# Layer 0's edge pass of a graph network: twelve buffers in place of three and six, sums added ten batches later, scatters in groups of eight

## What was changed

Layer 0's pass gets twelve one-hot buffers, twelve bf16 copies, twelve half-bank PSUM slots and twelve buffers of edge attributes. DVE adds the sum of batch b - 10 after the one-hots of batch b, where it was b - 2. A loop turn of that pass holds twelve batches on every engine; ranges are still read for six at a time. The wait for DVE's progress stands ahead of every eighth scatter, where it stood ahead of each. SP waits for PE and for the dot products before it refills a buffer. Products of batches that span more than 48 columns signal a semaphore of their own. The passes of layers 2 and 3 keep three buffers; in them one register move of each batch goes, and the lag is two as before.

```diff
@@ -981,28 +981,37 @@
             return held[0][2 * (s % UN):2 * (s % UN) + 2]
         return get
 
-    def edge_pass(p, nb, tail, width, part, keys, feats, ready, rstep, ACC, weight=None, count=False, srel=False, un=UN):
-
-
-        acc, mmd, oh, bd, dv, kx = (p.sem(n) for n in ("acc", "mmd", "oh", "bd", "dv", "kx"))
-
-        SELW = [p.tile([128, 3 * width + 128]) for _ in range(3)]
+    def edge_pass(p, nb, tail, width, part, keys, feats, ready, rstep, ACC, weight=None, count=False, srel=False, un=UN,
+                  deep=3, slots=None):
+
+        LAG = deep - 1 if deep <= 3 else deep - 2
+        acc, mmd, mmx, oh, bd, dv, kx = (p.sem(n) for n in ("acc", "mmd", "mmx", "oh", "bd", "dv", "kx"))
+
+        SELW = list(slots or ())
+        SELW += [p.tile([128, 3 * width + 128])[:] for _ in range(deep - len(SELW))]
         SEL = [t[:, 0:4 * width].rearrange("p (r n) -> p r n", r=4) for t in SELW]
         KX, TY = p.tile([128, 4]), p.tile([1, 1])
         if weight is not None:
             wd = p.sem("wd")
         if count:
-            SELB, ohb, rz = p.tile([128, 4, width], BF16), p.sem("ohb"), p.sem("rz")
+            NB_ = deep if deep > 3 else 1
+            SELB, ohb, rz = [p.tile([128, 4, width], BF16) for _ in range(NB_)], p.sem("ohb"), p.sem("rz")
         if srel:
             SF = [p.tile([128, 4]) for _ in range(2)]
             JK = [p.tile([128, 4, 128]) for _ in range(2)]
             sk, sr = p.sem("sk"), p.sem("sr")
-
+        vun = un if deep > 3 else UN
+        assert un % deep == 0 and vun % deep == 0
 
         num = PS[:, 7, 0:width] if not srel else IO[:, 0:width]
 
+        def place(q):
+            if deep <= 3:
+                return PS[:, q, 0:256]
+            return PS[:, q // 2, 256 * (q % 2):256 * (q % 2) + 256]
+
         def sel(e, s, kl):
-            return e.tensor_tensor(SEL[s % 3], num.unsqueeze(1).to_broadcast([128, 4, width]),
+            return e.tensor_tensor(SEL[s % deep], num.unsqueeze(1).to_broadcast([128, 4, width]),
                                    kl.unsqueeze(2).to_broadcast([128, 4, width]), ALU.is_equal)
 
         @p.on("vector")
@@ -1012,21 +1021,25 @@
             if srel:
                 e.memset(SF[0][:], 0.0)
                 e.memset(SF[1][:], 0.0)
+                if deep > 3:
+                    e.nop().then_inc(sr, LAG)
             if not srel:
                 e.tensor_copy(num, IO[:, 0:width])
             for t in SELW:
-                i = e.memset(t[:], 0.0)
+                i = e.memset(t, 0.0)
             link(i)
 
-            nu, na, nk, wp, wq = (reg(e, x_) for x_ in ("nu", "na", "nk", "wp", "wq"))
+            nu, na, nk, nx = (reg(e, x_) for x_ in ("nu", "na", "nk", "nx"))
+            ws = [reg(e, "ws") for _ in range(deep)]
             e.reg_mov(nu, 0)
-            e.reg_mov(na, 3)
+            e.reg_mov(na, deep)
             e.reg_mov(nk, 1)
+            e.reg_mov(nx, 1)
             e.nop().then_inc(kx, 1)
-            e.reg_mov(wp, 0)
-            e.reg_mov(wq, 0)
-            e.nop().then_inc(acc, 3)
-            get = unit_ranges(e, nb, part)
+            for w_ in ws:
+                e.reg_mov(w_, 0)
+            e.nop().then_inc(acc, deep)
+            get = unit_ranges(e, nb, part, vun)
             if count:
                 e.wait_ge(rz, 1)
 
@@ -1034,22 +1047,22 @@
                 ins.then_inc(kx, 1)
                 e.reg_add(nk, nk, 1)
 
-            def accumulate(q, wv, ends=True):
-                n_mm, n_acc = e.snap(nu), e.snap(na)
-                e.wait_ge(mmd, n_mm if ends else n_mm + 2)
+            def add(q, wv):
+                if count:
+
+                    both = AREA[:].rearrange("p (a n) -> p a n", a=3)[:, 0::2, bass.ds(wv, width)]
+                    return e.tensor_tensor(both, both, place(q).rearrange("p (a n) -> p a n", a=2)[:, :, 0:width], ALU.add)
+                return e.tensor_tensor(ACC[:, bass.ds(wv, width)], ACC[:, bass.ds(wv, width)], place(q)[:, 0:width], ALU.add)
+
+            def accumulate(q, wv, done, n_done):
+
+                n_acc = e.snap(na)
+                e.wait_ge(done, n_done)
                 e.wait_ge(acc, n_acc)
-                if count:
-
-                    both = AREA[:].rearrange("p (a n) -> p a n", a=3)[:, 0::2, bass.ds(wv, width)]
-                    i = e.tensor_tensor(both, both, PS[:, q, 0:256].rearrange("p (a n) -> p a n", a=2)[:, :, 0:width], ALU.add)
-                else:
-                    if ends:
-                        e.memset(TY[:], 0.0).then_inc(bd, 1)
-                    i = e.tensor_tensor(ACC[:, bass.ds(wv, width)], ACC[:, bass.ds(wv, width)],
-                                        PS[:, q, 0:width], ALU.add)
-                i.then_inc(acc, 1)
+                if not count and done is mmd and deep <= 3:
+                    e.memset(TY[:], 0.0).then_inc(bd, 1)
+                add(q, wv).then_inc(acc, 1)
                 e.reg_add(na, na, 1)
-                return i
 
             def step(b, s, it, last):
                 lo, hi = get(b, s, it, last)
@@ -1060,15 +1073,16 @@
                     with e.Fori(lo + width, hi, width) as wv:
                         e.wait_ge(kx, e.snap(nk))
                         sel(e, s, KX[:]).then_inc(oh, 1)
-                        e.reg_add(nu, nu, 1)
-                        accumulate(s % 3, wv, False)
+                        e.reg_add(nx, nx, 1)
+                        accumulate(s % deep, wv, mmx, e.snap(nx))
                         linked(e.tensor_scalar(KX[:], KX[:], float(width), None, ALU.subtract))
                 e.end_ifs()
                 sel(e, s, kl).then_inc(oh, 1)
-                e.reg_add(nu, nu, 1)
-                accumulate((s + 1) % 3, e.snap(wq, min_val=0, max_val=NN + 1))
-                e.reg_mov(wq, wp)
-                e.reg_mov(wp, lo)
+                if deep <= 3 or s % 2 == 0:
+                    e.reg_add(nu, nu, 1 if deep <= 3 else 2)
+                q = (s - LAG) % deep
+                accumulate(q, e.snap(ws[q], min_val=0, max_val=NN + 1), mmd, e.snap(nu))
+                e.reg_mov(ws[s % deep], lo)
                 if srel:
                     e.wait_ge(sk, b + 1)
                     e.wait_ge(ready[s], it * rstep + rstep)
@@ -1079,10 +1093,10 @@
                         if r == 0:
                             i.then_inc(bd, 1)
                     i.then_inc(sr, 1)
-            batches(e, nb, step)
-            for q, w_ in (((nb - 2) % 3, wq), ((nb - 1) % 3, wp)):
-                e.reg_add(nu, nu, 1)
-                accumulate(q, e.snap(w_, min_val=0, max_val=NN + 1))
+            batches(e, nb, step, vun)
+            for b in range(nb - LAG, nb):
+                n = b if deep <= 3 else min(b | 1, nb - 1)
+                accumulate(b % deep, e.snap(ws[b % deep], min_val=0, max_val=NN + 1), mmd, n + 1 + LAG)
             n_acc = e.snap(na)
             e.wait_ge(acc, n_acc)
             e.memset(TY[:], 0.0).then_inc(p.sem("edone"), 1)
@@ -1093,24 +1107,27 @@
             ku = reg(e, "ku")
             e.reg_mov(ku, 1)
             get = unit_ranges(e, nb, part, un)
-            for q in (1, 2):
+            e.nop().then_inc(mmx, 1)
+            for q in range(deep - LAG, deep):
                 if count:
-                    e.matmul(PS[:, q, 128:128 + width], ONE[:], SEL[2][:, 0, :], start=True, stop=True)
-                e.matmul(PS[:, q, 0:width], ONE[:], SEL[2][:, 0, :], start=True, stop=True).then_inc(mmd, 1)
-
-            def unit(s, m):
+                    e.matmul(place(q)[:, 128:128 + width], ONE[:], SEL[LAG][:, 0, :], start=True, stop=True,
+                             skip_group_check=True)
+                e.matmul(place(q)[:, 0:width], ONE[:], SEL[LAG][:, 0, :], start=True, stop=True, skip_group_check=True
+                         ).then_inc(mmd, 1)
+
+            def unit(s, m, done):
                 k = e.snap(ku)
                 e.wait_ge(oh, k)
                 e.wait_ge(acc, k)
                 for r in range(4):
-                    i = e.matmul(PS[:, s % 3, 0:128], feats(s)[0:m, r, 0:D], SELW[s % 3][0:m, width * r:width * r + 128],
-                                 start=(r == 0), stop=(r == 3))
+                    i = e.matmul(place(s % deep)[:, 0:128], feats(s)[0:m, r, 0:D], SELW[s % deep][0:m, width * r:width * r + 128],
+                                 start=(r == 0), stop=(r == 3), skip_group_check=True)
                 if count:
                     e.wait_ge(ohb, k)
                     for r in range(4):
-                        i = e.matmul(PS[:, s % 3, 128:128 + width], ONB[0:m, :], SELB[0:m, r, :],
-                                     start=(r == 0), stop=(r == 3))
-                i.then_inc(mmd, 1)
+                        i = e.matmul(place(s % deep)[:, 128:128 + width], ONB[0:m, :], SELB[s % NB_][0:m, r, :],
+                                     start=(r == 0), stop=(r == 3), skip_group_check=True)
+                i.then_inc(done, 1)
                 e.reg_add(ku, ku, 1)
 
```

(103 more changed lines are left out.)

## The computation

```python
def _L0_gnn_ref(x, edge_attr, u, W1, b1, W2, b2, edge_index):
    recv_agg = jax.ops.segment_sum(edge_attr, edge_index[1], num_segments=n)
    collected = jnp.concatenate([recv_agg, x, u_b], axis=-1)
    h = jax.nn.relu(collected @ W1 + b1)
    return h @ W2 + b2
# layer 1, the part that the pass prepares:
    rh = r_feat @ w_r.T              # r_feat is edge_attr_128
    s_rel = rh @ att_w[2 * d:]       # one number for each edge
    deg = jax.ops.segment_sum(jnp.ones_like(e), dst, num_segments=n)
# layers 2 and 3 sum gathered rows over edges with the same helper, edge_pass
```

## Baseline

| | |
|---|---|
| time, median of 3 runs | 9500.75 us (9498.69 to 9504.91) |
| the profiled execution: its time, its span | 9508.45 us, 9506.8 us |
| busy share PE, DVE, ACT, POOL | 76%, 65%, 34%, 46% |
| first and last addition of sums in layer 0's pass | 923.0 us, 1845.4 us |
| PE clock granted, 1000 to 1100 us and 1600 to 1700 us | 0.77, 0.74 of full speed |
| DMA in 1000 to 1100 us | 112 GB/s, 0.47 of the engines' time |

### Its profile

One profiled execution on the slowest core, in us unless ns is written; L12 is line 12 of the kernel. 1 busy time (PEld: TensorE's weight loads), 2 busy tenths in 40 slices (PEclk: granted clock), 3 DMA queues, 4 the chain that ended last, 5 costly groups with the idle time before them and its releaser, 6 DMA issues. The chain is left out here.

```text
span 9506.8 us, 218958 instructions
## 1 busy us (share of the span) xinstructions
PE 7184.0 (76%) x59496; PEld 6188.6 (65%) x59895; DVE 6194.2 (65%) x20052; ACT 3268.0 (34%) x9071; POOL 4361.3 (46%) x5518
## 2 busy tenths in 40 slices
PE   5944676699678888877776987775987775987777
PEld 5844666566466666666566776664987664886665
DVE  7999666533566666666666775556875556875556
ACT  4733222244222222222223540002650004667775
POOL 0000555400466656666643555553655561555551
PEclk8965777799666666666778998887998886998897
DMA  0001444311233333333334875556875553885553
GB/s 21 2 2 39 112 112 112 95 38 36 71 85 86 85 84 86 84 86 84 85 91 161 287 259 162 161 164 139 338 298 161 163 166 116 314 325 161 162 162 116
DMA packets 640402, 1262.20 MB, mean 133 GB/s; under 512 B 121108, under 2 KB 179132, under 8 KB 639896
## 3 DMA queue, kind: packets, MB, share of 16 engines
q1 hardware_dynamic: 418919, 704.46, 22.5%
q0 software_dynamic: 199040, 544.46, 21.1%
q10 hardware_dynamic: 22196, 10.20, 0.4%
HBM read 780.96 MB, written 477.75 MB: 132 GB/s over the span
## 5 line engine op out<-in xcount | busy, mean ns | idle before, releaser
L1214 POOL DMA_INDIRECT GS<-t1d,KI x1564 | 1484.4, 949 | 1039.7 <-issue 442.4
L1106 PE MATMUL PS<-w,GS 128*128 128x128 f32 x6128 | 900.5, 312 | 342.3 <-DVE w L1005 288.5
L1106 PE MATMUL PS<-w,AREA 128*128 128x128 f32 x6048 | 868.2, 307 | 335.1 <-DVE w L1005 280.0
L1106 PEld LDWEIGHTS PS<-w,GS 128*128 128x128 f32 x6128 | 848.0, 222 | 394.8 <-DVE w L1005 330.4
L1106 PEld LDWEIGHTS PS<-w,AREA 128*128 128x128 f32 x6048 | 814.3, 217 | 388.3 <-DVE w L1005 320.1
L1005 DVE TENSOR_TENSOR w<-PS,KI 128x512 f32<-128x512 f32 x964 | 666.6, 691 | 317.6 <-issue 306.3
L2549 PE MATMUL PS<-AREA 128*128 128x128 bf16 x13392 | 842.7, 220 | 20.0 <-ACT GS L2475 3.0
L2549 PEld LDWEIGHTS PS<-AREA 128*128 128x128 bf16 x13392 | 791.8, 98 | 75.7 <-POOL AREA L2493 4.8
L2524 DVE TENSOR_SCALAR AREA<-PS,w 128x1024 bf16<-128x1024 bf16 x558 | 715.8, 1283 | 159.5 <-DMA w<-dend 80.9
L2493 POOL TENSOR_TENSOR AREA<-AREA,w 128x192 int32<-128x192 int32 x1116 | 529.3, 507 | 470.3 <-PE PS L2549 294.3
L1665 ACT ACTIVATE w<-PS,w 128x48 f32<-128x48 f32 x1564 | 342.9, 302 | 1067.6 <-PE PS L1660 601.0
(11 more groups left out here) (431 smaller groups left out, 14109.7 us busy)
## 6 DMA issues: line engine op xcount, KB each, us to landing
xbuf<-GS SPq DMA_DIRECT2D x558, 512.0 KB
XR<-in_edge_attr SPq DMA_DIRECT2D x780, 256.0 KB
pbuf<-AREA SPq DMA_DIRECT2D x482, 256.0 KB
GS<-t1d,KI POOLq DMA_INDIRECT x1564
AREA<-t2d ACTq DMA_DIRECT2D x121, 64.0 KB
GS<-xbuf,KI POOLq DMA_INDIRECT x484
keyd<-AREA POOLq DMA_INDIRECT x482
AREA<-xbuf,KI POOLq DMA_INDIRECT x480
```

Source lines behind the costliest of these rows:

```text
L1106: i = e.matmul(PS[:, s % 3, 0:128], feats(s)[0:m, r, 0:D], SELW[s % 3][0:m, width * r:width * r + 128], start=(r == 0), stop=(r == 3))
L1214: e.indirect_dma_start(GS[0:m, s, r, 0:wide], None, table, bass.IndirectOffsetOnAxis(ap=idx[0:m, c:c + 1].bitcast(U32), axis=0)).then_inc( ...
```

## Timing with the edit

Change in run time: +0.98%.

The changed kernel took 9593.42 us, median of 6 runs (9586.7 to 9610.62), against 9501.47 us before: ratio 1.0098, 95% interval 1.0085 to 1.0111. It is 92 us slower, where 222 us less were forecast.

A forecast was written before the change was run, and what follows sets the result against it. Layer 0's pass was taken as bound by waits between DVE, ACT and PE; DVE's floor of 635 to 675 us plus some 25 us for stalls gives about 700 us, 222 less, so 9,280 us (9,215 to 9,400).

The forecast's parts named there:

- The pass is bound by waits between DVE, ACT and PE with two batches of slack.: Layer 0's pass, 922 us for 391 batches, 2.36 us each: no engine busy throughout, engines waiting on each other.
- An addition ten batches late finds its product ready, so 233.9 us go nearly whole.: DVE's idle time ahead of additions in layer 0's pass, 233.9 us waiting for products, should almost all vanish.
- POOL's scatters, 1.26 us apart, come close behind and may hold the end.: In layer 0's pass, POOL's 482 scatters need 607 us, close behind DVE, and may set its end.
- PE recovers its clock.: PE, fed from a backlog, returns to full clock, eight products taking 1.14 us instead of 2.05, and outruns DVE.
- DVE's floor is 391 x 1.52 us plus 40 to 80 us, 635 to 675 us.: DVE's least time for layer 0's pass: 594 us of batches at 1.52 us each, plus 40 to 80 us.
- The waits at turns shrink at most by half with loops of twelve.: DVE's 80.6 us idle ahead of one-hots, at loop turns and range reads, shrink by half at most.
- the rival that the prediction named at ten us or more a turn: Doubled DVE and PE loop bodies are refetched, ten us or more at 33 turns: about 9,580 us; slower: 0.04.
- Layers 2 and 3 stay as they are.: The passes after layer 0 for layers 2 and 3 were forecast to keep their times, no gain or loss.

## Afterwards

### Why the prediction was wrong

The forecast was 9,280 us (9,215 to 9,400) with 0.93 for faster; the kernel took 9,593 us. The main cause of the measured outcome is the grouping of the scatters: POOL's indirect DMAs, issued 1.26 us apart, all but stop the other engines, in this pass from the third to the fifth of a group on. With the wait ahead of each scatter put back and all else kept, the kernel took 9402.72 us against 9402.70 us of the kernel before on that chip, so the whole 0.98% was gone. Groups of eight alone in the kernel before cost 215 us (9617.83 against 9402.70 us).

- *The pass is bound by waits between DVE, ACT and PE with two batches of slack.* This step failed first. With the scatters moved out and nothing else changed the pass took 684.9 us, with three buffers and lag two, and DVE waited for PE no more; it was 922 us on the first chip and about 880, by the estimate below, on this one. The 233.9 us ahead of the additions, 155.8 of them put down to "remote", came with the scatters and went with them: in the kernel before 181 of the scatters in the pass already followed the last within 1.4 us.
- *An addition ten batches late finds its product ready, so 233.9 us go nearly whole.* The wait went (25.9 us left), the time did not, as the starved engine was DVE itself. No depth of buffers helps an engine that can't start an instruction. Idle time moved to the one-hots (80.6 to 171.1 us), the dot products and PE's own "issue".
- *POOL's scatters, 1.26 us apart, come close behind and may hold the end.* The number was right and its meaning was missed. They were priced as POOL's time, 607 us beside the others, and at nothing for the others; they are the others' time as well. The 1.52 us of DVE and the 0.30 us gap of POOL were taken from a stretch in which a stall of 2.81 us follows right behind the third of three such scatters; looking on by two microseconds would have shown it. The lines of the kernel before that follow the scatter at 1409.51 us:

```profile
1411.35 0.36 ACT L1145 ACTIVATE w<-w 128x192 bf16<-128x192 f32 x1 [4.16 <-remote]
1411.45 0.25 DVE L1044 TENSOR_TENSOR AREA<-AREA,PS 128x96 f32 x1 [2.81 <-remote]
```

- *PE recovers its clock.* It did not: the granted clock was 0.74 to 0.76 of full speed in the changed kernel's pass, where it was 0.74 to 0.79; without scatters it was 0.94 with the same three buffers.
- *DVE's floor is 391 x 1.52 us plus 40 to 80 us, 635 to 675 us.* About right for a pass without scatters and with loops of six: 670.0 us with six buffers, 684.9 us with three.
- *The waits at turns shrink at most by half with loops of twelve.* Wrong in sign: without scatters loops of twelve took 791.4 us and loops of six 670.0 us. This was the rival that the prediction named at ten us or more a turn (33 turns of ten us less the 222 us won give 9,609 us, not the 9,580 that it states); it measured 3.8 us a turn, real, but not what made the kernel slower, since with each wait put back the pass with loops of twelve still took only 855.5 us. Deep buffers repay part of what scatters cost: the groups of eight made the pass 1119.1 us with three buffers and 976.5 us with twelve, though on different chips.
- *Layers 2 and 3 stay as they are.* They lost 42 us, 27 in the third pass and 15 in the fourth. The rewritten helper alone, with layer 0's pass as before, made the kernel 10.3 us slower on one chip; the rest is unexplained. On the chip where each wait was put back, this hidden loss is about what offsets the gain of the pass: the time behind the pass was 22 us longer there than in the kernel before with groups of eight alone, by the two spans and pass ends (7619.4 and 7597.4 us). The pass of the unchanged kernel on that chip was not traced; with 7597 us behind its pass and 924 us ahead of it, of a span of 9401 us, it would be about 880 us, an estimate.

Not tried: scatters spaced evenly at 2 us or more, and six deep with scatters in the pass. What inside the chip is held up stays open. Each start that is held back is also a record of the profile, and no run here settles whether the recording takes part; the groups' loss of 196 us or more stands in all three executions beside the profiled one.

### What to carry to other kernels

When several engines are idle at once for "issue" or "remote", look at what the remaining engine does in that stretch before buffers are added: a stall of all engines is not a dependence between them. Spread indirect DMAs of POOL out, one between batches rather than in groups, and move all of them out of a phase once, as a test, to see what the phase costs without them. Read that phase alone: what POOL has to do behind the moved DMAs comes late, and others wait for it. Before a loop body is doubled, count the instruction-fetch packets in the phase; here 5.2 packets more a turn went with 3.8 us more a turn, and the longer body cost more than the turns that it saved.

### What the runs showed of the hardware

- Scatters of 128 pieces of 20 bytes, issued by POOL 1.26 us apart, all but stop the other engines: PE started 33 instructions in a row 2.80 us apart with no wait in the program between most of them, where twelve took 1.50 us just before, with the DMA engines busy 0.03 of the time. DMA bandwidth is not what is short.
- When the stall sets in does not go by the number of scatters alone: with light work beside them 17 and 20 scatters passed first, with 182 and 206 starts of the other engines, and in the pass, at up to 46 starts each, two to four. It lasts until about 3 us after the last scatter's start.
- Spacing matters. In the kernel before, a scatter more than 2 us behind the last left 41 starts in 1.26 us, near the 44 without scatters; one 1.4 to 2 us behind left 30, one less than 1.4 us behind 23 (47, 40 and 33 with twelve buffers and a wait ahead of each scatter).
- The stall reaches engines between instructions that have no wait, PE inside an accumulation included: starts 1.4 us apart in the pass, 1.4 to 2.8 us in the dense part. What is held up inside was not shown.
- Loops that were not fetched at six batches a turn (4 packets in 670 us) were at twelve (167 packets in 791 us), with 3.8 us more of DVE's time per turn.
